# An AdaLN and LoRA-expert layer on one core: one low-part piece moved in VectorE's order of the first pair

## The chip, the cores and the metric

One Trainium2 chip, one of its cores. The metric is device time in microseconds (us) of one execution of the program. Each kernel is run several times; the median is compared. One further execution is recorded by the hardware profiler, and all durations and instants below come from it.

## The reference

The input x is 32 x 64 x 1024 (f32). A small network turns a 32 x 128 condition into softmax weights over 8 kernels of 64 x 64; their mix multiplies each sample of x from the left and adds a mixed bias. The result h (2048 tokens of 1024) goes through a linear layer and a two-of-eight gated LoRA, and x is added:

```python
att = softmax(gelu(gelu(cond @ W0 + b0) @ W1 + b1) @ W2 + b2)
h = einsum('boi,bih->boh', einsum('bk,koi->boi', att, weight), x) + (att @ bias_k)[:, :, None]
gates = top-2 of softmax(h @ gate_W.T), made to sum to 1
out = x + h @ W_base.T + einsum(einsum(h, A) * gates * 2.0, B)
```

## The kernel before

The 2048 tokens are 16 tiles of 128 rows (two samples each). As the mix acts on rows and the linear layers on columns, the kernel first multiplies x by all weights (gate, A and W_base side by side, 1096 columns in three groups g of 364, 366 and 366), giving z, and then mixes z with a block-diagonal 128 x 128 matrix per tile, giving o. LoRA's part is added into the same PSUM banks.

Every f32 operand is kept as a high part (rounded to the fp32r type) and a low part (the rest), and each product is three matmuls: high by high, high by low, low by high. ScalarE makes a high part by a copy, VectorE then the low part by a subtraction. Names: `*_high` on ScalarE, `*_low` on VectorE.

Tiles 0 to 3 are done one by one. From tile 4 on the tiles go in **pairs** (tiles 2j and 2j + 1, j = 2 to 7; the first pair has q = 0), and column groups 1 and 2 of a pair are made with fewer products, from sums and differences of halves of x (`ss_add`, `ss_high`, `ss_low`, numbers 1 to 4, tiles s_raw, s_hi, s_lo) and of weight pieces (`t_sum`, `t_high`, `t_low`, numbers 1 to 4, two halves each). Piece 3 of these is written in place over weights of the last group, so that its low part is in w_lo. A page's row of L831 with w_lo is thus `t_low(3, ...)`.

The order of the work is written out by hand, for each engine by itself, in a function `pair` (VectorE L1063, ScalarE L631, TensorE L1386), and semaphores join them. An engine's queue is in order. In the first pair the following matter:

- VectorE (L1081 to L1112): z's low part of the even tile, its block parts, the third tile's outputs, low parts of the second and first sums, `t_low(3, 0)` and `t_low(3, 1)` (L831), tile 5's block parts (`bb_low`, L996, two of 64 x 64), the low part of z of tile 5, group 0 (`zz_low`, L976, from s_ps), then the third sum (`ss_add`, L985), `u_step` (L1061), its low part (`ss_low`, L989), and the fourth sum. Then come the gating of both tiles (`gating2`, L1007), the steps u3 and c22 (L1061), z's low part of group 1 (L976) and the rest.
- TensorE (L1420 to L1460): a product into bank_a, `mixed` of tile 4 (L1377 to L1379), the product of the second sum, `mixed(bank_f0, 1, 0, NO * q + 2)` of tile 5 into t_ps, the product of the first sum into s_ps, that of the third sum with group 2's weights (w_hi, w_lo), the second half of bank_a's, two transposes for LoRA (L1445), the product with t_4, `mixed`, LoRA's matmuls and the product of the fourth sum. The next pair begins with `z_zero` (L1341 to L1343) and a `mixed` that needs z's low part of group 2 of the pair before.
- ScalarE (L664 to L695): block high parts, a copy of bank_a (L671), z's high part of tile 5 (L607), high parts of the third and fourth sums (L611), the exponentials (L681), z's high part of group 1 (after bank_a's second product), copies of the transposes, and the next pair's x (L615).

What TensorE waits for round the change:

```python
pe.wait_ge(bb_lo, 4 * q + 4)                 # mixed(bank_f0, 1, 0, NO * q + 2):
pe.wait_ge(zz_hi, n); pe.wait_ge(zz_lo, n)
...
pe.wait_ge(u_done, NU * q + 1)               # product(bank_b, s_part(3), w_part(2, 0)):
pe.wait_ge(s_lo_ready, NS * q + 3)
pe.wait_ge(t_lo_ready, 8)                    # first pair only
...
pe.wait_ge(u_done, NU * q + 2)               # product(bank_b, x_part(1, 1), t_part(4))
```

ScalarE waits for `t_lo_ready` 8 as well, ahead of the third sum's high part in the first pair.

Of the kernel before, what the change touches and what calls it, by code (L numbers as in the profile page):

```python
# [74 lines left out]
def build(nc, x, xt, wext, wn, bt, small, out):  # L75
# [3 lines left out]
    with ExitStack() as ctx:  # L79
# [209 lines left out]
        def piece(w, n):  # L289
            g, q = n // PER_G, n % PER_G  # L290
            at = KC * FIRST[g] + q * PC * WIDTH[g]
            return w[:, at:at + PC * WIDTH[g]]
# [13 lines left out]
        def z_cols(z, g):  # L306
            return z[:, FIRST[g]:FIRST[g] + WIDTH[g]]
# [399 lines left out]
        def _(dve):  # L707
# [95 lines left out]
            def add_out(j, parity, dst=None):  # L803

                t = 2 * j + parity
                dst = out_sb[:, parity, :] if dst is None else dst
                dve.wait_ge(xn_loaded[parity], (j + 1) * 16)
                if t == 3:
                    dve.wait_ge(out_stored[1], 16)
                for g in range(G):  # L810
                    cols = slice(OUT0[g], OUT0[g] + OUTN[g])
                    dve.wait_ge(main_done, G * t + g + 1)
                    nc.vector.tensor_tensor(dst[:, cols], o_ps[g][:, SKIP[g]:SKIP[g] + OUTN[g]],
                                            x_nat[:, parity, cols], ALU.add).then_inc(evacuated, 1)
# [11 lines left out]
            def t_low(n, h):  # L826
                dve.wait_ge(t_hi_ready, {1: 0, 2: 2, 4: 4, 3: 6}[n] + h + 1)
                hi, lo = (t_hi[n], t_lo[n]) if n != 3 else (w_hi, w_lo)
                at = slice(h * 2 * WB, (h + 1) * 2 * WB) if n != 3 else slice(KC * FIRST[2] + h * 2 * WB,
                                                                            KC * FIRST[2] + (h + 1) * 2 * WB)  # L830
                nc.vector.tensor_tensor(lo[:, at], piece(w_raw, T_RAW[n] + h), hi[:, at].bitcast(F32),  # L831
                                        ALU.subtract).then_inc(t_lo_ready, 1)

            def xx_low(n, parity):
                dve.wait_ge(xx_hi, n)
                nc.vector.tensor_tensor(xt_lo[:, parity, :], xt_raw[:, parity, :],  # L836
                                        xt_hi[:, parity, :].bitcast(F32), ALU.subtract).then_inc(xx_lo, 1)
# [135 lines left out]
            def zz_low(n, src, g):  # L973

                dve.wait_ge(zz_hi, n)
                nc.vector.tensor_tensor(z_cols(z_lo, g), src, z_cols(z_hi, g).bitcast(F32),  # L976
                                        ALU.subtract).then_inc(zz_lo, 1)

            def ss_add(q, n):

                a, b, op = {1: (xt_raw[:, 1, 0:D // 2], xt_raw[:, 1, D // 2:D], ALU.add),
                            2: (s_raw[1][:, :], xt_raw[:, 0, 0:D // 2], ALU.subtract),
                            3: (xt_raw[:, 0, 0:D // 2], xt_raw[:, 1, 0:D // 2], ALU.subtract),
                            4: (xt_raw[:, 0, D // 2:D], s_raw[0][:, :], ALU.subtract)}[n]
                nc.vector.tensor_tensor(s_raw[n % 2 if n != 4 else 1][:, :], a, b, op).then_inc(s_added, 1)  # L985
# [6 lines left out]
            def bb_low(q, t, parity):  # L992
                dve.wait_ge(bb_hi, 4 * q + 2 * parity + 2)
                for s in range(2):
                    rows = slice(CH * s, CH * (s + 1))
                    nc.vector.tensor_tensor(blk_lo[rows, parity, rows],  # L996
                                            agg[rows, bass.ds(t, 1), :].rearrange("p t c -> p (t c)"),
                                            blk_hi[rows, parity, rows].bitcast(F32),
                                            ALU.subtract).then_inc(bb_lo, 1)
# [60 lines left out]
            def u_step(out, a, b):  # L1060
                nc.vector.tensor_tensor(out[:, :], a[:, :], b[:, 0:WB], ALU.add).then_inc(u_done, 1)  # L1061

            def pair(j, first=False, last=False):  # L1063
                q = j - J0
                if first:
                    t_low(4, 0)
                    t_low(4, 1)
                else:
                    dve.wait_ge(p_done, NP * q)
                    u_step(u2, u2, bank_c)  # L1070
                    xx_low(2 * q + 1, 1)
                    zz_low(NO * q - 1, u2[:, :], 2)
                    dve.wait_ge(s_lo_ready, NS * q)
                if first:
                    dve.wait_ge(t_lo_ready, 2)
                dve.wait_ge(xt_loaded[0], 16 * j)
                dve.wait_ge(xt_loaded[1], 16 * j)
                ss_add(q, 1)
                dve.wait_ge(s_added, NS * q + 1)
                ss_add(q, 2)  # L1080
                zz_low(1 if first else NO * q, bank_z[:, 0:WIDTH[0]], 0)  # L1081
                if first:
                    bb_low(q, 2 * j, 0)
                    add_out(J0 - 1, 1)
                    ss_low(q, 2)
                    ss_low(q, 1)
                    t_low(3, 0)
                    t_low(3, 1)
                    bb_low(q, 2 * j + 1, 1)
                    zz_low(NO * q + 2, bank_c[:, 0:WIDTH[0]], 0)  # L1090
                else:
                    empty(NO * q - 3, o_ps[2], 0, 2)
                    bb_low(q, 2 * j, 0)
                    zz_low(NO * q + 1, c22[:, :], 2)
                    dve.wait_ge(xn_loaded[1], 16 * j)
                    dve.wait_ge(out_stored[1], 16 * (j - 1))
                    empty(NO * q - 2, bank_f0, 1, 0)
                    empty(NO * q - 1, o_ps[1], 1, 1)
                    ss_low(q, 1)
                    ss_low(q, 2)  # L1100
                dve.wait_ge(s_lo_ready, NS * q + 2)
                ss_add(q, 3)
                if not first:
                    empty(NO * q, o_ps[2], 1, 2)
                    bb_low(q, 2 * j + 1, 1)
                if first:
                    dve.wait_ge(p_done, 2)
                    dve.wait_ge(p1_copied, 1)
                    u_step(u2, u2, bank_b)
                ss_low(q, 3)  # L1110
                dve.wait_ge(s_lo_ready, NS * q + 3)
                ss_add(q, 4)  # L1112
                if not first and not last:
                    mix_product(2 * j + 2)
                if not first:
                    ss_low(q, 4)
                    if not last:
                        mix_sum(2 * j + 2)
                    zz_low(NO * q + 2, bank_c[:, 0:WIDTH[0]], 0)
                if not first:  # L1120
                    dve.wait_ge(p_done, NP * q + 2)
                    dve.wait_ge(p1_copied, q + 1)
                    u_step(u2, u2, bank_b)
                gating2(q, j, first)
                dve.wait_ge(p_done, NP * q + 4)
                dve.wait_ge(u_done, NU * q + 1)
                u_step(u3, u2, bank_b)
                dve.wait_ge(u_done, NU * q + 2)
                u_step(c22, u3, bank_c)
                if last:  # L1130
                    dve.wait_ge(last_hi, 1)
                    nc.vector.tensor_tensor(zl_lo[:, :], c22[:, :], zl_hi[:, :].bitcast(F32),
                                            ALU.subtract).then_inc(last_lo, 1)
                if not first and not last:
                    mix_product(2 * j + 3)
                zz_low(NO * q + 3, bank_a[:, 0:WB], 1)
                if first:
                    ss_low(q, 4)
                    mix_kernels(2 * j + 2)
                elif not last:  # L1140
                    mix_sum(2 * j + 3)
                if not last:
                    xx_low(2 * q + 2, 0)
                dve.wait_ge(p_done, NP * q + 6)
                dve.wait_ge(u_done, NU * q + 3)
                u_step(u3, u2, bank_b)
                dve.wait_ge(xn_loaded[0], 16 * (j + 1))
                dve.wait_ge(out_stored[0], 16 * j)
                empty(NO * q + 1, o_ps[0], 0, 0)
                empty(NO * q + 2, o_ps[1], 0, 1)  # L1150
                zz_low(NO * q + 4, u3[:, :], 1)
                if first:
                    mix_kernels(2 * j + 3)
# [363 lines left out]
```

## Time and profile before

| | us |
|---|---|
| median of 3 runs | 237.66 (237.49 to 237.70) |
| the profiled execution's own time | 237.16 |
| its span, first to last instruction | 235.4 |
| TensorE busy (matmul) | 230.7, 98% |
| VectorE busy | 193.6, 82% |
| ScalarE busy | 98.1, 42% |
| GpSimd busy | 3.2, 1% |
| granted TensorE clock, mean | 1.00 |

The engines are PE (TensorE, PEld its weight loads), DVE (VectorE), ACT (ScalarE), POOL (GpSimd) and SP (SyncE, which issues the DMAs). Instants count from the first instruction of the span. L and a number is a line of the kernel. A busy TensorE isn't TensorE at its peak: matmuls overlap, so the distance from one start to the next says more than a duration, and so it is with VectorE, whose next instruction often starts before the one ahead has ended.

### The profile page before, as it was taken

The numbers are of one execution on the slowest core, as the hardware profiler recorded it, in microseconds if no ns is written. First come the engines' busy times: TensorE is split into PE (matmuls) and PEld (weight loads), VectorE is DVE, ScalarE is ACT, GpSimd is POOL, SyncE is SP. The second block draws the span as 40 slices with busy tenths as digits, with TensorE's granted clock in tenths as the row PEclk, the third lists the DMA queues.
The fourth block names the chain that finished last, engine by engine and source line by source line (L and its number), as shares of the span: only waits on it lengthen the run. The fifth ranks groups of instructions, "written<-read, shape, count | busy, mean of one in ns | idle before, by whom it ended". The sixth has DMA issues, their size and how long they took to land.

```text
span 235.4 us, 4143 instructions
## 1 busy us (share of the span) xinstructions
PE 230.7 (98%) x1360; PEld 226.8 (96%) x1360; DVE 193.6 (82%) x469; ACT 98.1 (42%) x219; POOL 3.2 (1%) x20
## 2 busy tenths in 40 slices
PE   8999999999999999999999999999999999999994
PEld 5999999999999999999999999999999999999993
DVE  3889888999999989998787777797787967785754
ACT  2595299664264234432344306433244413452120
POOL 5000000000000000000000000000000000000000
PEclk9999999999999999999999999999999999999999
DMA  6999969224720550086004720068002740055013
GB/s 179 388 404 311 409 228 333 105 92 179 264 95 0 180 178 3 1 284 253 0 1 177 250 109 0 0 244 291 0 0 88 269 178 0 3 180 178 3 55 124
DMA packets 12381, 35.53 MB, mean 151 GB/s; under 512 B 2608, under 2 KB 3024, under 8 KB 12368
## 3 DMA queue, kind: packets, MB, share of 16 engines
q1 hardware_dynamic: 12368, 35.37, 41.9%
q8 instruction: 7, 0.11, 0.2%
q14 instruction: 6, 0.05, 0.1%
HBM read 26.93 MB, written 8.39 MB: 150 GB/s over the span
## 4 chain that ended last, share of the span: by engine, by line
PE 76%; DVE 12%; SPq 3%; ACT 3%; issue 2%; DMA 2%; POOL 0%; ACTq 0%; POOLq 0%
PE z_ps L1365 8%; PE z_ps L1367 8%; PE z_ps L1366 8%; PE s_ps L1365 3%; PE s_ps L1366 3%; PE s_ps L1367 3%; PE z_ps L1342 3%; PE s_ps L1342 3%; PE z_ps L1341 3%; PE z_ps L1343 3%; PE s_ps L1341 3%; PE s_ps L1343 3%; PE o_ps L1377 2%; PE o_ps L1378 2%; PE o_ps L1208 2%
## 5 line engine op out<-in xcount | busy, mean ns | idle before, releaser
L611 ACT ACTIVATE s_hi<-s_raw 128x512 fp32r<-128x512 f32 x24 | 15.0, 628 | 23.3 <-DVE s_raw L985 23.1
L1184 PE MATMUL z_ps<-w_hi,xt_hi 128*128 128x366 f32 (+1 forms) x72 | 23.9, 332 | 0.0
L1186 PE MATMUL z_ps<-w_hi,xt_lo 128*128 128x366 f32 (+1 forms) x72 | 23.7, 330 | 0.0
L1185 PE MATMUL z_ps<-w_lo,xt_hi 128*128 128x366 f32 (+1 forms) x72 | 23.7, 329 | 0.0
L989 DVE TENSOR_TENSOR s_lo<-s_raw,s_hi 128x512 fp32r<-128x512 f32 x24 | 16.0, 688 | 1.6 <-ACT s_hi L611 1.0
L1061 DVE TENSOR_TENSOR u<-u,z_ps 128x366 f32<-128x366 f32 x18 | 9.6, 534 | 9.3 <-PE z_ps L1367 9.3
L607 ACT ACTIVATE z_hi<-z_ps 128x364 fp32r<-128x364 f32 (+1 forms) x12 | 5.7, 475 | 26.8 <-PE z_ps L1367 21.6
L1341 PE MATMUL z_ps<-w_hi,xt_hi 128*128 128x364 f32 x48 | 15.9, 331 | 0.0
L1342 PE MATMUL z_ps<-w_lo,xt_hi 128*128 128x364 f32 x48 | 15.9, 330 | 0.0
L1367 PE MATMUL z_ps<-w_hi,xt_lo 128*128 128x366 f32 x48 | 15.9, 330 | 0.0
L1342 PE MATMUL s_ps<-w_lo,xt_hi 128*128 128x364 f32 x48 | 15.8, 330 | 0.0
L1343 PE MATMUL z_ps<-w_hi,xt_lo 128*128 128x364 f32 x48 | 15.8, 329 | 0.0
L1366 PE MATMUL z_ps<-w_lo,xt_hi 128*128 128x366 f32 x48 | 15.8, 329 | 0.0
L1341 PE MATMUL s_ps<-w_hi,xt_hi 128*128 128x364 f32 x48 | 15.8, 329 | 0.0
L1365 PE MATMUL z_ps<-w_hi,xt_hi 128*128 128x366 f32 x48 | 15.8, 329 | 0.0
L1343 PE MATMUL s_ps<-w_hi,xt_lo 128*128 128x364 f32 x48 | 15.7, 328 | 0.0
L1004 DVE TENSOR_TENSOR out_sb<-o_ps,x_nat 128x366 f32<-128x366 f32 (+1 forms) x29 | 14.4, 515 | 0.7 <-PE o_ps L1208 0.7
L836 DVE TENSOR_TENSOR xt_lo<-xt_raw,xt_hi 128x1024 fp32r<-128x1024 f32 x11 | 13.4, 1220 | 0.5
L607 ACT ACTIVATE z_hi<-u 128x366 fp32r<-128x366 f32 x12 | 6.1, 512 | 18.2 <-DVE u L1061 18.2
L1185 PEld LDWEIGHTS z_ps<-w_lo,xt_hi 128*128 128x128 f32 x72 | 13.6, 189 | 0.0
L1186 PEld LDWEIGHTS z_ps<-w_hi,xt_lo 128*128 128x128 f32 x72 | 13.6, 189 | 0.0
L1184 PEld LDWEIGHTS z_ps<-w_hi,xt_hi 128*128 128x128 f32 x72 | 13.6, 189 | 0.0
(234 smaller groups left out, 689.1 us busy)
## 6 DMA issues: line engine op xcount, KB each, us to landing
x_nat<-x_in SPq DMA_DIRECT2D x16, 512.0 KB, 4.0
xt_raw<-xt_in SPq DMA_DIRECT2D x14, 512.0 KB, 4.0
out<-out_sb SPq DMA_DIRECT2D x13, 512.0 KB, 2.9
w_nat<-wn_in SPq DMA_DIRECT2D x8, 512.0 KB, 8.4
w_raw<-wext_in SPq DMA_DIRECT2D x8, 366.0 KB, 8.3
w_raw<-wext_in SPq DMA_DIRECT2D x4, 364.0 KB, 5.7
xt_raw<-xt_in SPq DMA_DIRECT2D x4, 256.0 KB, 5.0
out<-out_sb SPq DMA_DIRECT2D x2, 329.0 KB, 2.3
```

Source lines behind the costliest of these rows:

```text
L611: nc.scalar.activation(s_hi[n][:, :], s_raw[n % 2 if n != 4 else 1][:, :], ACT.Copy).then_inc(s_hi_ready, 1)
L989: nc.vector.tensor_tensor(s_lo[n][:, :], s_raw[n % 2 if n != 4 else 1][:, :], s_hi[n][:, :].bitcast(F32), ALU.subtract).then_inc(s_lo_read ...
L1004: nc.vector.tensor_tensor(out_sb[:, parity, cols], bank[:, SKIP[g]:SKIP[g] + OUTN[g]], x_nat[:, parity, cols], ALU.add).then_inc(emptied, 1)
L1184: nc.tensor.matmul(dst, hi, w_cols(w_hi, g, k), start=(k == 0), stop=False)
L1185: nc.tensor.matmul(dst, hi, w_cols(w_lo, g, k), start=False, stop=False)
L1186: last = nc.tensor.matmul(dst, lo, w_cols(w_hi, g, k), start=False, stop=(k == KC - 1))
L1341: nc.tensor.matmul(dst, hi, w_cols(w_hi, 0, k), start=(k == 0), stop=False)
L1342: nc.tensor.matmul(dst, hi, w_cols(w_lo, 0, k), start=False, stop=False)
L1343: mm = nc.tensor.matmul(dst, lo, w_cols(w_hi, 0, k), start=False, stop=(k == KC - 1))
L1365: nc.tensor.matmul(dst, a_hi, c_hi, start=start and k == 0, stop=False, skip_group_check=True)
L1366: nc.tensor.matmul(dst, a_hi, c_lo, start=False, stop=False, skip_group_check=True)
L1367: mm = nc.tensor.matmul(dst, a_lo, c_hi, start=False, stop=k == HK - 1, skip_group_check=True)
```

## The change

In the first pair VectorE does the second half of piece 3's low part after tile 5's block parts and z's low part, no longer before them.

```diff
@@ -1085,9 +1085,9 @@
                     ss_low(q, 2)
                     ss_low(q, 1)
                     t_low(3, 0)
-                    t_low(3, 1)
                     bb_low(q, 2 * j + 1, 1)
                     zz_low(NO * q + 2, bank_c[:, 0:WIDTH[0]], 0)
+                    t_low(3, 1)
                 else:
                     empty(NO * q - 3, o_ps[2], 0, 2)
                     bb_low(q, 2 * j, 0)
```

## Rows read from the trace of the kernel before

**Rows 1.** Waits of TensorE, whole span: total us, times, longest.

```profile
PE t_ps L1377 <- DVE z_lo L976: 0.2, 1, 0.2
```

**Rows 2.** Timeline of TensorE round that wait: start, duration, what.

```profile
79.81 0.33 PE L1366 MATMUL z_ps<-t_lo,s_hi 128*128 128x366 f32 x1
79.98 0.33 PE L1367 MATMUL z_ps<-t_hi,s_lo 128*128 128x366 f32 x1
80.55 0.41 PE L1377 MATMUL t_ps<-z_hi,blk_hi 128*128 128x364 f32 x1 [0.24 <-DVE z_lo L976]
80.79 0.33 PE L1378 MATMUL t_ps<-z_hi,blk_lo 128*128 128x364 f32 x1
```

**Rows 3.** Timeline of VectorE, 77 to 83 us.

```profile
77.71 1.75 DVE L831 TENSOR_TENSOR w_lo<-w_raw,w_hi 128x732 fp32r<-128x732 f32 x2
79.37 0.46 DVE L996 TENSOR_TENSOR blk_lo<-agg,blk_hi 64x64 fp32r<-64x64 f32 x2
79.86 0.54 DVE L976 TENSOR_TENSOR z_lo<-s_ps,z_hi 128x364 fp32r<-128x364 f32 x1
80.31 0.68 DVE L985 TENSOR_TENSOR s_raw<-xt_raw 128x512 f32<-128x512 f32 x1
...
81.76 0.69 DVE L989 TENSOR_TENSOR s_lo<-s_raw,s_hi 128x512 fp32r<-128x512 f32 x1 [0.31 <-ACT s_hi L611]
```

**Rows 4.** Timeline of ScalarE, 75 to 79 us.

```profile
75.48 0.52 ACT L621 ACTIVATE blk_hi<-agg 64x64 fp32r<-64x64 f32 x2
...
78.38 0.47 ACT L607 ACTIVATE z_hi<-s_ps 128x364 fp32r<-128x364 f32 x1
```

**Rows 5.** Timeline of TensorE at the places where it is next released.

```profile
83.31 0.34 PE L1366 MATMUL z_ps<-w_lo,s_hi 128*128 128x366 f32 x1
...
87.16 0.33 PE L1445 MATMUL z_ps<-ident_r,split 128*128 128x128 f32 x2
...
87.56 0.34 PE L1366 MATMUL z_ps<-t_lo,xt_hi 128*128 128x366 f32 x1
...
96.42 0.33 PE L1343 MATMUL z_ps<-w_hi,xt_lo 128*128 128x364 f32 x1
...
96.92 0.33 PE L1378 MATMUL o_ps<-z_hi,blk_lo 128*128 128x366 f32 x1
```

**Rows 6.** Timeline of VectorE: the gating's last step, and z's low part of group 2.

```profile
86.08 0.29 DVE L1057 TENSOR_TENSOR split<-lora,split 128x128 fp32r<-128x128 f32 x1
...
95.99 0.53 DVE L976 TENSOR_TENSOR z_lo<-u,z_hi 128x366 fp32r<-128x366 f32 x1
```

**Rows 7.** Timeline of VectorE and ScalarE, 86.5 to 88 us.

```profile
86.28 0.53 DVE L1061 TENSOR_TENSOR u<-u,z_ps 128x366 f32<-128x366 f32 x1
...
86.85 0.54 DVE L1061 TENSOR_TENSOR c<-u,s_ps 128x366 f32<-128x366 f32 x1
...
87.36 0.48 ACT L607 ACTIVATE z_hi<-z_ps 128x366 fp32r<-128x366 f32 x1 [2.94 <-PE z_ps L1367]
...
87.87 0.54 DVE L976 TENSOR_TENSOR z_lo<-z_ps,z_hi 128x366 fp32r<-128x366 f32 x1 [0.49 <-ACT z_hi L607]
```

**Rows 8.** All waits of VectorE, 76 to 98 us.

```profile
DVE z_lo L976 <- ACT z_hi L607: 0.5, 1, 0.5
DVE s_lo L989 <- ACT s_hi L611: 0.3, 1, 0.3
```

**Rows 9.** Load of the next x: issue and landing; ScalarE's first use of it.

```profile
L315 SPq DMA_DIRECT2D xt_raw<-xt_in x1: 346/346/346, 83.2 to 83.2; - x1
DMA to landing us min/median/max: 3.8/3.8/3.8
...
88.05 1.06 ACT L615 ACTIVATE xt_hi<-xt_raw 128x1024 fp32r<-128x1024 f32 x1
```

**Rows 10.** Busy time, steady part: us, PE, PEld, DVE, ACT, POOL, PEclk, DMA share, GB/s.

```profile
97.00:230.00 133.00, 133.00 (x803) 133.00 (x802) 104.65 (x265) 47.39 (x114) 0.00 (x0) 1.00 0.32 114
```

**Rows 11.** Waits from 98 to 230 us, VectorE for z's high part.

```profile
DVE z_lo L976 <- ACT z_hi L607: 9.8, 14, 1.1
```

## The prediction

> **What bounds the kernel now.** I read the views in this order: the page's busy shares, the waits of TensorE, the timeline round its one late wait, the timelines of VectorE and ScalarE there, and then the points after it at which TensorE could be held again. TensorE is busy for 98% of the span. Behind its start-up wait it has one wait that the list counts [rows 1]: L1377 into t_ps, which is `mixed(bank_f0, 1, 0, ...)` of the first pair, waits 0.2 us for VectorE's z_lo (L976). The timeline shows what this costs in full [rows 2]. Matmuls start every 0.17 us (79.81, 79.98). The next two would start at 80.15 and 80.32; they start at 80.55 and 80.79, so from the second on all is **0.47 us** late (the first one after a stall takes 0.24 until the next starts, so the listed 0.2 is less than the loss). The z_lo it waits for ends at 79.86 + 0.54 = 80.40 [rows 3], so the second matmul starts 0.39 behind the release.
>
> VectorE is in its own way there: it does both t_low(3) pieces (77.71, 1.75 us for two), then tile 5's block parts (79.37), then z's low part (79.86), then the third sum's addition (80.31), without a break [rows 3]. What the last two of these need was there before: ScalarE had the block's high part by 75.48 + 0.52 = 76.00 and z's high part by 78.38 + 0.47 = 78.85 [rows 4].
>
> **The change, part by part.** No instruction is added or taken away; SyncE's and GpSimd's queues are not touched, and what moves issues no DMA. In VectorE's order one t_low piece goes behind the block parts and z_lo.
>
> Spacings: one t_low takes (79.37 - 77.71) / 2 = 0.83 until the next starts, the two block parts 79.86 - 79.37 = 0.49, z_lo 80.31 - 79.86 = 0.45 [rows 3]. New order: t_low(3, 0) at 77.71, block parts at 78.54, z_lo at 79.03 to 79.57, t_low(3, 1) at 79.48, the addition at 79.48 + 0.83 = 80.31, where it was. z's high part is there 0.18 before z_lo wants it (78.85 against 79.03) [rows 4].
>
> TensorE needs z_lo by 80.32 - 0.39 = 79.93 if it is not to stall; it has it at 79.57. **The stall goes: -0.47.** The piece that is now later ends at 79.48 + 0.92 = 80.40. Its readers are TensorE's product with w_lo (83.31 is its second matmul) and ScalarE's third s_hi, which waits for the addition at 80.31 to 80.99 anyway. Cost 0, covered by that addition; uncovered it would be the part beyond 80.99.
>
> One pair of neighbours is not in the trace of before: z_lo and then t_low. If t_low starts as the addition does behind z_lo, it costs 0. If it waits for z_lo to be all done (0.54 + 0.03 in place of 0.45, the 0.03 as between the block parts' end, 79.83, and z_lo [rows 3]) it costs 0.12, and every later VectorE instruction is late by it. I take 0, as its nearest row is z_lo followed by the addition, which has the same partitions. The Trainium skill (VectorE: DVE Perf Modes, Two Vector instructions with no wait between them) has a rule for it: an instruction is held until all earlier ones have finished when its inputs or its output start in another quadrant of partitions than those of the one before. By that rule the second block part and z_lo are held in both orders and t_low in neither, which gives a sum of -0.47, while the row-bound with a held t_low gives -0.35.
>
> **What is late next.** Three places decide how much of the 0.47 comes through.
> (a) The product with the third sum: its s_lo ends at 81.76 + 0.69 = 82.45 [rows 3] and does not move, since it hangs on the addition at 80.31. With 0.39 the second matmul can start at 82.84; TensorE wants it at 83.31 - 0.47 = 82.84 [rows 5]. Margin 0.00, which I price at 0.01, with 0 and 0.05 as bounds.
> (b) The transposes need the gating's last step, 86.08 + 0.29 = 86.37 [rows 6]. They start at 87.16 [rows 5], now 86.70; with the second matmul 0.39 behind a release and 0.17 behind the first, the release is wanted 0.22 before that, at 86.48: in time by 0.11, so 0. The product behind them needs u3, 86.28 + 0.53 = 86.81 [rows 7]; VectorE's gating has no wait on TensorE that binds, so this doesn't move. 86.81 + 0.39 = 87.20 against the wanted 87.56 - 0.47 = 87.09 [rows 5]: 0.11 late. TensorE is then only 0.36 ahead.
> (c) At the start of the next pair TensorE was already held a little: behind 96.42 the second matmul of `mixed` would start at 96.76 and starts at 96.92, 0.16 late, as z_lo ends at 95.99 + 0.53 = 96.52 (0.40 before it) [rows 5, 6]. So the 0.11 of (b) is paid out of these 0.16 if VectorE's chain comes earlier. It does: ScalarE's z_hi at 87.36 follows TensorE's product, and VectorE had 0.49 idle for it before 87.87 [rows 7, 8]. With TensorE 0.46 earlier, z_lo starts at 87.41, just behind the c step (86.85 + 0.54 = 87.39). From there to 96.52 VectorE has no wait [rows 8], so z_lo ends at 96.06, and the second matmul starts at 96.46 in place of 96.92: **-0.46**. The load that ScalarE's next instruction but one reads was issued at 83.2 and landed 3.8 later, at 87.0; ScalarE reads it at 88.05, now at 87.6 [rows 9]: covered.
>
> From 97 to 230 us TensorE is busy for 133.00 of 133.00, at granted clock 1.00, its higher level, 2.4 GHz [rows 10]; all else there follows it, so a lead at 97 reaches the end. **Sum -0.46**: the profiled execution of 237.16 becomes 236.70. The median of the runs shown is 237.66, 0.50 above that execution; I put the same 0.46 under it: **237.20**. A measurement of this kernel can tell about 0.2% from no change, that is 0.48 us: my forecast lies right at this bound.
>
> **Rivals.**
> 1. *Only part comes through.* t_low is held (-0.35), or (a) costs its 0.05, or more as the s_hi between varies. For it: the margin at (a) is nil. Against it: the same in-order engine gave such spacings throughout. About -0.3: 237.35. Chance 0.15.
> 2. *The lead is lost*, as another chain from before (VectorE's start of the next pair) holds TensorE at its old time: 237.65. For it: VectorE had no wait from 87.87 to 96.52, so if its lead isn't passed on by ScalarE at 87.36, (c) keeps the old time. Against it: the 0.49 idle [rows 8]. Chance 0.07. That the change doesn't do what it says would look the same; the rows leave no room for it, as the waits are met in time.
> 3. *Slower.* z_lo now stands ahead of t_low(3, 1) and of the third sum, so if ScalarE's z_hi comes later than in this trace, all of VectorE behind it waits. This decides from z_hi ending 0.18 later (79.03) on; the gain is eaten at 0.18 + 0.46. VectorE's longest such wait for z_hi in the steady part is 1.1 us [rows 11]; one of that length here, ended by z_hi, gives -0.46 + 1.1 = +0.64: 238.3. Against it: z_hi hangs on a TensorE matmul that had no wait before it. Chance 0.05.
> 4. *More than the sum*, both TensorE stalls gone (0.47 + 0.16 = 0.63): 237.03. It needs VectorE to gain more than its idle time of 0.49, which the c step forbids. Chance 0.04.
>
> **The numbers.** The forecast keeps 0.69. Runs shown differ by 0.2 us, so an outcome round -0.46 falls on either side of the bound of 0.48: I give 0.34 to faster and 0.35 to no difference. With rival 4, faster is 0.38; with rivals 1 and 2, same is 0.57; slower 0.05. The range takes the forecast with 0.2 to 0.25 on its lower side and rival 1 and most of rival 2 on the upper: 236.95 to 237.6.
>
> **What would show it.** In the changed profile, TensorE's wait at L1377 for z_lo near 80 us is gone; z_lo starts near 79.03; the addition still starts near 80.31; small gaps of about 0.1 stand near 87 us; the gap at the next pair's first L1377 is about 0.1 and not 0.16; VectorE's idle 0.49 before 87.87 is gone; TensorE is without gaps from 97 us on. Wrong it is if the addition starts later than 80.35, if the stall stays or comes back before the third sum's product, or if `mixed` near 96.5 starts where it did.

## The result and the profile after

| | before | after |
|---|---|---|
| median of 10 runs each, us | 237.51 (237.04 to 237.70) | 237.01 (236.52 to 237.25) |
| ratio after / before | | 0.9974, interval 0.9963 to 0.9986 |
| profiled execution, us | 237.16 | 237.25 |
| its span, us | 235.4 | 235.5 |

The changed kernel is faster, by 0.50 us in the medians and by 0.26% (0.14 to 0.37%, or 0.3 to 0.9 us) in the ratio. (The ratio isn't the quotient of the two medians, which is 0.9979 here; in the sets below the two differ by up to 0.0008.) I had forecast 0.46 us but had put most of the chance on a difference too small to tell. The profiled execution shows no gain at all, so first the page's total must be taken apart.

TensorE's waits in the trace of after (total us, times, longest):

```profile
PE t_ps L1259 <- POOL ones_r L436: 1.1, 1, 1.1
PE o_ps L1273 <- DVE w_hi L888: 0.7, 1, 0.7
PE t_ps L1224 <- DVE lora_split L800: 0.4, 1, 0.4
```

The wait of [rows 1] is gone. Two others are there that the trace of before didn't list: one for VectorE's high part of the first weights, and one for the gating of tile 3 near 66 us. Ahead of the latter VectorE itself waits for the row sums' DMA, for 0.8 us in this execution and 0.2 in that of before:

```profile
DVE out_sb L817 <- DMA w_sum<-row_sums: 0.8, 1, 0.8
```

All of this lies ahead of the place that the change touches. The timeline of VectorE at that place (start, duration, what), and ScalarE's high part for z of group 1:

```profile
78.47 0.91 DVE L831 TENSOR_TENSOR w_lo<-w_raw,w_hi 128x732 fp32r<-128x732 f32 x1
79.30 0.46 DVE L996 TENSOR_TENSOR blk_lo<-agg,blk_hi 64x64 fp32r<-64x64 f32 x2
79.80 0.54 DVE L976 TENSOR_TENSOR z_lo<-s_ps,z_hi 128x364 fp32r<-128x364 f32 x1
80.25 0.91 DVE L831 TENSOR_TENSOR w_lo<-w_raw,w_hi 128x732 fp32r<-128x732 f32 x1
81.08 0.69 DVE L985 TENSOR_TENSOR s_raw<-xt_raw 128x512 f32<-128x512 f32 x1
...
82.52 0.69 DVE L989 TENSOR_TENSOR s_lo<-s_raw,s_hi 128x512 fp32r<-128x512 f32 x1 [0.31 <-ACT s_hi L611]
...
87.06 0.53 DVE L1061 TENSOR_TENSOR u<-u,z_ps 128x366 f32<-128x366 f32 x1
87.62 0.54 DVE L1061 TENSOR_TENSOR c<-u,s_ps 128x366 f32<-128x366 f32 x1
87.63 0.48 ACT L607 ACTIVATE z_hi<-z_ps 128x366 fp32r<-128x366 f32 x1 [2.44 <-PE z_ps L1367]
88.14 0.54 DVE L976 TENSOR_TENSOR z_lo<-z_ps,z_hi 128x366 fp32r<-128x366 f32 x1
...
96.27 0.53 DVE L976 TENSOR_TENSOR z_lo<-u,z_hi 128x366 fp32r<-128x366 f32 x1
```

t_low(3, 0) starts 0.76 later than before (78.47 against 77.71), so 0.76 has to be taken off VectorE's instants to compare them with the old ones. The spacings are those of [rows 3] in the new order: 0.83, 0.50, 0.45, 0.83. z_lo is at 79.80 - 0.76 = 79.04 of the old scale, the addition at 80.32. From z_lo of group 1 (88.14, without the idle 0.49 of [rows 7]) VectorE is only 0.27 behind the old instants, so it has gained 0.49.

TensorE at the places of [rows 2, 5]:

```profile
80.72 0.33 PE L1367 MATMUL z_ps<-t_hi,s_lo 128*128 128x366 f32 x1
80.89 0.33 PE L1377 MATMUL t_ps<-z_hi,blk_hi 128*128 128x364 f32 x1
81.06 0.33 PE L1378 MATMUL t_ps<-z_hi,blk_lo 128*128 128x364 f32 x1
...
83.25 0.33 PE L1367 MATMUL s_ps<-t_hi,s_lo 128*128 128x366 f32 x1
83.58 0.33 PE L1366 MATMUL z_ps<-w_lo,s_hi 128*128 128x366 f32 x1
...
87.43 0.34 PE L1445 MATMUL z_ps<-ident_r,split 128*128 128x128 f32 x2
87.64 0.43 PE L1365 MATMUL z_ps<-t_hi,xt_hi 128*128 128x366 f32 x1
87.91 0.33 PE L1366 MATMUL z_ps<-t_lo,xt_hi 128*128 128x366 f32 x1
...
96.75 0.33 PE L1343 MATMUL z_ps<-w_hi,xt_lo 128*128 128x364 f32 x1
96.94 0.41 PE L1377 MATMUL o_ps<-z_hi,blk_hi 128*128 128x366 f32 x1
97.19 0.33 PE L1378 MATMUL o_ps<-z_hi,blk_lo 128*128 128x366 f32 x1
```

From the last matmul ahead of `mixed` to the second matmul of the next pair's `mixed` it was 96.92 - 79.98 = 16.94 us and is 97.19 - 80.72 = 16.47: **0.47 less**. Behind that, TensorE and its weight loads are busy without a break, as before [rows 10]:

```profile
97.00:230.00 133.00, 133.00 (x802) 133.00 (x802) 104.67 (x265) 47.19 (x113) 0.00 (x0) 1.00 0.32 114
```

I use this way of reading for all experiments: three matmuls of TensorE found in each trace, and the distances between them. M1 is the second matmul of tile 3's first z group (group 0, L1185, 51.50 in the trace of before), M2 the L1367 at 79.98, M3 the L1378 at 96.92.

| kernel | M1 | M2 | M3 | M1 to M2 | M2 to M3 | ratio of the timed runs |
|---|---|---|---|---|---|---|
| before | 51.50 | 79.98 | 96.92 | 28.48 | 16.94 | |
| control (before again) | 51.61 | 80.29 | 97.23 | 28.68 | 16.94 | 1.0001 (0.9992 to 1.0010) |
| block_only | 51.83 | 80.30 | 97.24 | 28.47 | 16.94 | 1.0009 (0.9995 to 1.0022) |
| both_late | 51.36 | 79.84 | 96.94 | 28.48 | 17.10 | 1.0013 (1.0004 to 1.0022) |
| z_first | 51.84 | 80.26 | 97.06 | 28.42 | 16.80 | 0.9987 (0.9972 to 1.0003) |
| after | 51.75 | 80.72 | 97.19 | 28.97 | 16.47 | 0.9974 (0.9963 to 0.9986) |
| again (the change) | 51.94 | 80.53 | 97.00 | 28.59 | 16.47 | 0.9978 (0.9969 to 0.9987) |
| change_again (the change) | 51.28 | 80.01 | 96.48 | 28.73 | 16.47 | 0.9969 (0.9954 to 0.9984) |
| mix_later | 51.24 | 79.74 | 96.09 | 28.50 | 16.35 | 0.9968 (0.9952 to 0.9984) |
| sums_late_before | 51.61 | 79.89 | 96.71 | 28.28 | 16.82 | 0.9980 (0.9970 to 0.9990) |
| sums_late | 51.31 | 79.59 | 96.04 | 28.28 | 16.45 | 0.9969 (0.9954 to 0.9983) |
| both_moves | 52.90 | 81.17 | 97.46 | 28.27 | 16.29 | 0.9947 (0.9926 to 0.9968) |

In the profiled execution of after, TensorE lost 0.49 between M1 and M2 against that of before and was 0.25 late at M1 already: that ate the 0.47. The loss from M1 to M2 goes with VectorE's wait for the row sums, whatever the order of the first pair: where that wait was 0.2 us, M1 to M2 took 28.42 and 28.48; at 0.4 us 28.59, at 0.5 us 28.68 and 28.73, at 0.8 us 28.97. And from M3 to the last matmul it is 134.81 to 134.85 us in all twelve traces, so what was won or lost at M3 reaches the end as it is.

### The profile page after: what moved, and what is told of

Its sections match the earlier page's. It is cut to its first block, busy times and chain, and to the rows that moved or that the text cites. A ratio compares the mean times of both kernels' runs of the same rounds, so it can differ in the third digit from the quotient of the medians.

```text
span 235.5 us, 4143 instructions
## 1 busy us (share of the span) xinstructions
PE 230.0 (98%) x1360; PEld 226.3 (96%) x1360; DVE 193.4 (82%) x469; ACT 98.0 (42%) x219; POOL 3.4 (1%) x20
## 4 chain that ended last, share of the span: by engine, by line
PE 79%; DVE 7%; DMA 4%; SPq 4%; ACT 3%; issue 1%; ACTq 0%
PE z_ps L1365 9%; PE z_ps L1367 9%; PE z_ps L1366 9%; PE s_ps L1365 3%; PE z_ps L1341 3%; PE s_ps L1342 3%; PE z_ps L1342 3%; PE s_ps L1367 3%; PE s_ps L1366 3%; PE z_ps L1343 3%; PE s_ps L1341 3%; PE s_ps L1343 3%; DMA xt_raw<-xt_in 3%; PE o_ps L1208 2%; PE o_ps L1207 2%; PE o_ps L1377 2%
## 5 line engine op out<-in xcount | busy, mean ns | idle before, releaser
L1185 PE MATMUL z_ps<-w_lo,xt_hi 128*128 128x366 f32 (+1 forms) x72 | 23.7, 329 | 0.0
L1367 PE MATMUL z_ps<-w_hi,xt_lo 128*128 128x366 f32 x48 | 15.9, 330 | 0.0
L1185 PEld LDWEIGHTS z_ps<-w_lo,xt_hi 128*128 128x128 f32 x72 | 13.6, 189 | 0.0
```

The lines of the kernel that those rows point to most:

```text
L1185: nc.tensor.matmul(dst, hi, w_cols(w_lo, g, k), start=False, stop=False)
L1367: mm = nc.tensor.matmul(dst, a_lo, c_hi, start=False, stop=k == HK - 1, skip_group_check=True)
```

## The experiments

**again** and **control**: the changed kernel and the kernel before once more, no edit.

> The changed kernel once more, timed on a chip shared with the next three. Theory A (TensorE's stall at mixed of tile 5 is gone, and VectorE's idle 0.49 us before z's low part of group 1 is used up, so both engines are ahead by about 0.5): 0.50 us under the kernel before, ratio 0.9979. Theory B (the true gain is the 0.46 or less of the sum and the rest is scatter of the runs): 0.4 us or less. In the profile by either: mixed's wait gone, TensorE without gaps from 97 us on.

> The kernel before against itself, to see how far a ratio of such runs lies from 1 by scatter alone. Both theories: 1.0000, within 0.001. If it is off by more than 0.001, a gain of 0.2% can't be told from scatter by one set of runs. I also look at VectorE's wait for the spread row sums near 60 us (0.2 us in the trace of before, 0.8 in the trace of after): if the runs differ there, that is where the scatter comes from.

Measured: 236.94 against 237.28 us (ratio 0.9978; by the medians 0.34 and not the 0.50 expected), and 237.31 against 237.28 (1.0001). The control's interval says that a ratio can be read to about 0.001 here. M2 to M3 is 16.47 and 16.94, as in the first pair of traces. VectorE's wait for the row sums was 0.4 and 0.5 us, in between the 0.2 and 0.8 of the first two traces, so it moves from run to run in the same kernel.

**block_only**: only the block parts go ahead.

```diff
                     t_low(3, 0)
-                    t_low(3, 1)
                     bb_low(q, 2 * j + 1, 1)
+                    t_low(3, 1)
                     zz_low(NO * q + 2, bank_c[:, 0:WIDTH[0]], 0)
```

> Tile 5's block parts alone go ahead of t_low(3, 1); z's low part stays behind both. Theory A: z's low part starts at 79.86 as before (times on the scale of the trace of before), TensorE keeps its stall of 0.47, and the time is that of before, ratio 1.000. Rival (the block parts' own wait or their being held behind a 128-partition instruction counts): a part of the gain, 0.1 us or more, is there already.

Measured: 1.0009, M2 to M3 16.94, with VectorE so:

```profile
78.04 0.92 DVE L831 TENSOR_TENSOR w_lo<-w_raw,w_hi 128x732 fp32r<-128x732 f32 x1
78.87 0.47 DVE L996 TENSOR_TENSOR blk_lo<-agg,blk_hi 64x64 fp32r<-64x64 f32 x2
79.37 0.92 DVE L831 TENSOR_TENSOR w_lo<-w_raw,w_hi 128x732 fp32r<-128x732 f32 x1
80.21 0.53 DVE L976 TENSOR_TENSOR z_lo<-s_ps,z_hi 128x364 fp32r<-128x364 f32 x1
```

z_lo is where it was (M2 - 0.09 here, M2 - 0.12 in [rows 2, 3]) and TensorE loses the same. The whole gain lies in z_lo's place.

**both_late**: both t_low pieces go behind z_lo.

```diff
-                    t_low(3, 0)
                     bb_low(q, 2 * j + 1, 1)
                     zz_low(NO * q + 2, bank_c[:, 0:WIDTH[0]], 0)
+                    t_low(3, 0)
                     t_low(3, 1)
```

> Both t_low(3) pieces go behind z's low part: TensorE gets z's low part earlier still, but VectorE would want it at 78.20 while ScalarE has the high part only at 78.85, so VectorE idles about 0.68 us and all of it behind is 0.68 late. Theory A (what VectorE does behind it sets TensorE's later starts): TensorE has no stall at mixed, but is held at the third sum's product and at u3, and is about 0.2 us behind the kernel before at 97 us: 0.2 over before, ratio 1.001, 0.7 over the changed kernel. Rival (only TensorE's wait for z's low part counts, VectorE has slack behind it): as the changed kernel, 0.5 under before.

Measured: 237.44 us, ratio 1.0013, M2 to M3 17.10, that is 0.16 over before. VectorE waits 0.70 us for z's high part, and the addition comes late:

```profile
77.58 0.47 DVE L996 TENSOR_TENSOR blk_lo<-agg,blk_hi 64x64 fp32r<-64x64 f32 x2
78.75 0.54 DVE L976 TENSOR_TENSOR z_lo<-s_ps,z_hi 128x364 fp32r<-128x364 f32 x1 [0.70 <-ACT z_hi L607]
79.21 1.74 DVE L831 TENSOR_TENSOR w_lo<-w_raw,w_hi 128x732 fp32r<-128x732 f32 x2
80.86 0.69 DVE L985 TENSOR_TENSOR s_raw<-xt_raw 128x512 f32<-128x512 f32 x1
...
82.31 0.69 DVE L989 TENSOR_TENSOR s_lo<-s_raw,s_hi 128x512 fp32r<-128x512 f32 x1 [0.31 <-ACT s_hi L611]
```

TensorE has no stall at `mixed`, but it stands before the third sum's product, the place (a) of the prediction:

```profile
82.36 0.32 PE L1367 MATMUL s_ps<-t_hi,s_lo 128*128 128x366 f32 x1
83.10 0.40 PE L1365 MATMUL z_ps<-w_hi,s_hi 128*128 128x366 f32 x1 [0.42 <-issue]
83.35 0.33 PE L1366 MATMUL z_ps<-w_lo,s_hi 128*128 128x366 f32 x1
```

The list names no releaser for this stall ("issue"). The last thing that the product needs by these rows is the third sum's s_lo, which ends at 82.31 + 0.69 = 83.00, 0.35 before the second matmul.

So the mechanism of the third rival, VectorE held by z's high part, is real: with one step more of the same move it decides. The slack in front of it was the 0.18 us of [rows 3, 4].

**z_first**: z_lo ahead of the block parts.

```diff
                     t_low(3, 0)
-                    bb_low(q, 2 * j + 1, 1)
                     zz_low(NO * q + 2, bank_c[:, 0:WIDTH[0]], 0)
+                    bb_low(q, 2 * j + 1, 1)
                     t_low(3, 1)
```

> t_low(3, 0), z's low part, block parts, t_low(3, 1): z's low part would be wanted by VectorE at 78.54 and has its high part at 78.85, so VectorE idles 0.34 us and all of it behind is 0.34 late, while TensorE's stall at mixed is gone (both are done by 79.79, it needs them by 79.93). Theory A (VectorE's place sets what comes through at 97 us): -0.17 against before, ratio 0.9993, between the changed kernel and the kernel before. Rival (only TensorE's wait counts): as the changed kernel, 0.5 under before.

Measured: 237.15 against 237.34 us, ratio 0.9987 (0.9972 to 1.0003), by itself unclear; but M2 to M3 is 16.80, 0.14 under before, where 0.17 was expected and the rival wanted 0.5. VectorE's rows have the wait:

```profile
78.01 0.91 DVE L831 TENSOR_TENSOR w_lo<-w_raw,w_hi 128x732 fp32r<-128x732 f32 x1
79.18 0.54 DVE L976 TENSOR_TENSOR z_lo<-s_ps,z_hi 128x364 fp32r<-128x364 f32 x1 [0.25 <-ACT z_hi L607]
```

z_lo starts 79.18 - 78.01 = 1.17 behind t_low and not 0.83, so VectorE is 0.34 late, as worked out (the listed 0.25 counts only from t_low's end). TensorE is held in front of the third sum's product here too: its second matmul comes 0.31 behind cadence.

Together the four orders give -0.47, -0.14, 0 and +0.16 us at M3, against -0.46, -0.17, 0 and +0.2 worked out. Three of the four are free of TensorE's stall at `mixed` (the changed kernel, z_first, both_late), yet they end 0.63 us apart. What comes through is set by how late VectorE is behind it: in all of these traces, M3 starts 0.39 to 0.40 us after the end of z's low part of group 2.

**mix_later**: VectorE's second pair is written out ahead of the loop and takes over tile 7's mixing kernels.

```diff
+                if second:
+                    mix_kernels(2 * j + 1)
                 zz_low(1 if first else NO * q, bank_z[:, 0:WIDTH[0]], 0)
...
-                if first:
-                    mix_kernels(2 * j + 3)
...
             pair(J0, first=True)
-            with dve.Fori(J0 + 1, PAIRS - 1) as j:
+            pair(J0 + 1, second=True)
+            with dve.Fori(J0 + 2, PAIRS - 1) as j:
                 pair(j)
```

> On top of the change, VectorE does tile 7's mixing kernels (L747 and L753, 1.3 us) in the second pair, where it has idle time, and no longer between z's low parts of the first. What still holds TensorE at the next pair's first mixed (0.08 us or so over its cadence in the trace of after) is then gone. Theory A: TensorE gets 0.58 us ahead of the kernel before at 97 us (0.41 behind the product with t_4, and 0.17 that the old stall at 96.7 had), 0.1 more than the change: 0.55 to 0.6 under before. Rival (the second pair has no room for it): TensorE gets gaps between 98 and 112 us, time as the changed kernel or above.

Measured: ratio 0.9968, 236.54 against 237.34 us. M2 to M3 is 16.35, 0.59 under before (0.58 expected) and 0.12 under the change. The timed runs gave more, 0.80, but their interval (0.4 to 1.1 us) takes in the 0.59. VectorE's second pair outside the loop, without the moved kernels, was not run by itself. TensorE has no wait near the pair's start nor in the second pair; the matmuls there follow in cadence (lines are one higher in this kernel):

```profile
95.75 0.34 PE L1344 MATMUL z_ps<-w_hi,xt_lo 128*128 128x364 f32 x1
95.92 0.33 PE L1378 MATMUL o_ps<-z_hi,blk_hi 128*128 128x366 f32 x1
96.09 0.34 PE L1379 MATMUL o_ps<-z_hi,blk_lo 128*128 128x366 f32 x1
```

**sums_late** and **sums_late_before**: tile 4's low part of x ahead of the wait for the row sums, on the changed kernel and on the one before.

```diff
                 add_out(1, 0, out_mid)
+                x_low_next(4, 0)
                 dve.wait_ge(sums_shared, 16)
                 late_bias(1)
                 late_bias(0)
-                x_low_next(4, 0)
```

> On top of the change, VectorE does tile 4's low part of x (1.2 us) before it waits for the spread row sums, so that their DMA lands behind other work. In the traces VectorE waited 0.25 to 0.77 us for it, and TensorE lost 0.08 to 0.5 us at the transpose near 66 us. Theory A: that wait and that loss go, VectorE comes to 80 us with 0.25 or more in hand, and the gaps at 87.6 and 96.9 us go too: 0.7 to 0.9 under before, ratio 0.997 or lower, and the runs scatter less than the 0.7 us of before. Rival (scatter comes from the first 20 us, the wait is hidden): as the changed kernel, 0.5 under.

> The same move in the kernel before, without the change. Theory A (the stall at mixed is VectorE's being late by its own chain, so what VectorE gains ahead of 80 us shortens it): VectorE gains 0.25 us or more, the stall shrinks from 0.47 by about 0.2, and the time is 0.25 to 0.4 under before. The change then brings less on top of it (0.3 to 0.5, the difference to the run with both). Rival (the stall hangs on something else, ScalarE's z_hi or the block parts): the stall stays at 0.47.

Measured: ratios 0.9969 and 0.9980 (236.49 and 236.90 against 237.34 us). The second is 0.44 us under before, a little more than the 0.25 to 0.4 expected; from M1 to M3 it is 0.32. M1 to M2 is 28.28 in both, where it lay between 28.42 and 28.97 in all kernels with the wait: that wait cost TensorE 0.14 to 0.69 us, differently in each execution. In the kernel before, VectorE's lead shortens the stall at `mixed`, as expected, but by 0.12 and not 0.2:

```profile
79.89 0.33 PE L1367 MATMUL z_ps<-t_hi,s_lo 128*128 128x366 f32 x1
80.33 0.41 PE L1377 MATMUL t_ps<-z_hi,blk_hi 128*128 128x364 f32 x1
80.58 0.33 PE L1378 MATMUL t_ps<-z_hi,blk_lo 128*128 128x364 f32 x1
```

(80.58 - 79.89 = 0.69, against 0.81 in [rows 2]). TensorE gains by the move too, so VectorE's lead over it grew only from 79.98 - 77.71 = 2.27 to 2.40 (its first t_low starts at 77.49). On top of it the change is worth 16.82 - 16.45 = 0.37 and no longer 0.47. One part of the expectation for sums_late missed: the gap at the next pair's `mixed` did not go. It grew back to its old 0.17 (matmuls at 95.54 and 96.04, cadence would give 95.87):

```profile
95.54 0.33 PE L1343 MATMUL z_ps<-w_hi,xt_lo 128*128 128x364 f32 x1
95.80 0.41 PE L1377 MATMUL o_ps<-z_hi,blk_hi 128*128 128x366 f32 x1
96.04 0.33 PE L1378 MATMUL o_ps<-z_hi,blk_lo 128*128 128x366 f32 x1
```

VectorE can't use a lead there, since z_lo of group 1 waits for TensorE's product again; behind it its own chain is too long by that much. Nor did the scatter become clearly smaller: one of the 12 runs was at 238.16, the others lay between 236.23 and 236.76.

**both_moves**: the change with both, and **change_again**: the change alone beside it.

> The change with both further moves (tile 4's low part ahead of the wait for the row sums, tile 7's mixing kernels in the second pair). With the sums' move alone TensorE was 0.69 us ahead between 60 and 97 us and still had the stall of 0.17 at the next pair's first mixed. Theory A (that stall is VectorE's chain from z's low part of group 1 on, which the mixing kernels lengthen by 1.3 us): the stall is gone as well, TensorE 0.86 ahead at 97 us and without a gap from 60 us on, time 0.85 to 0.9 under before, ratio 0.9963. Rival (the two moves win the same time twice): 0.7 under before, as with either alone.

> The changed kernel on the same chip as the run with both further moves. As in the run before of the same kernel: 0.47 us ahead between 79.6 and 97 us in the profile, ratio 0.998 (0.5 under before). If the local lead is again 0.47 while the ratio differs by over 0.0005, the first 66 us make the difference, not the change.

Measured: both_moves 236.46 us against 237.53 of the kernel before, ratio 0.9947; change_again 236.84 us, 0.9969. M2 to M3 is 16.29 (0.65 under before) and M1 to M3 44.56 against 45.42, 0.86 under, as worked out (and 1.06 under the control's 45.62, whose wait for the row sums was longer). TensorE and its weight loads have no gap from 60 us on:

```profile
60.00:98.00 38.00, 38.00 (x231) 38.00 (x230) 36.78 (x85) 15.72 (x34) 0.00 (x0) 1.00 0.32 112
```

TensorE's busy time (38.00, x231) alone wouldn't show this: in sums_late, with its gap of 0.17, it is 38.00 too, and only the weight loads' 37.78 tells.

The interval of both_moves (0.9926 to 0.9968) takes in the expected 0.9963. It is the fastest of the kernels here by its median, but the intervals of it and of mix_later and sums_late overlap. Its profiled execution was at M1 1.40 us later than that of before, so the profile's total (237.68) alone would have called it slower. change_again has 16.47 a third time, while its ratio is 0.0009 under that of again: that difference isn't the change's, and the two intervals overlap.

## Why the prediction was right or wrong

**The call was wrong. The mechanism was right, with one price of it off, and the price put on the scatter of the runs was wrong.** I gave 0.57 to "within 0.2%", and the kernel came out measurably faster, by 0.26%. The time of 237.20 is 0.19 above the measured 237.01 and inside the range. Of these 0.19, 0.15 are the base, as three runs of the kernel before had a median of 237.66 and the ten runs 237.51; 0.04 is the gain (0.46 against 0.50).

- *The stall at mixed, -0.47.* It went: M2 to the second matmul of `mixed` is 80.79 - 79.98 = 0.81 before and 81.06 - 80.72 = 0.34 after, 0.47 less.
- *VectorE's order costs nothing, the addition stays.* Right, 80.32 of the old scale against 80.31. The pair that the trace of before didn't have, z_lo and then t_low, starts 80.25 - 79.80 = 0.45 apart, as the unheld spacing I took. With this the rule of the Trainium skill (VectorE: DVE Perf Modes, Two Vector instructions with no wait between them) agrees: t_low is not held behind z_lo. In block_only, where by the rule it is held behind the second block part, it starts at 79.37, 0.03 after that part's end (78.87 + 0.47 = 79.34), while behind z_lo it starts 0.09 before z_lo's end (80.25 against 80.34).
- *(a), the third sum's product, 0.01 with bounds 0 and 0.05.* It cost nothing: s_lo ends at 82.52 + 0.69 = 83.21, and the second matmul comes in cadence at 83.58, 0.37 later. The 0.39 behind a release, taken from the stall at `mixed`, was too much for this product. Where it is held, in both_late and z_first, its second matmul comes 0.34 to 0.35 behind s_lo's end, so the margin was about 0.03 and not nil.
- *(b), u3.* 0.11 worked out. The transposes are at 87.43 against 87.16, 0.27 behind, and the product's second matmul at 87.91 against 87.56, 0.35 behind: it cost 0.08. The same price was off: u3 ends at 87.06 + 0.53 = 87.59, and the second matmul comes 0.32 behind it. Why it is 0.39 at `mixed` and less at these two products stays open.
- *(c), the next pair.* Right: the 0.08 came back there (97.19 against 96.92, 0.27 behind), out of the old stall of 0.16. Counted from M2, ScalarE's z_hi starts at 87.63 - 80.72 = 6.91 and not at 87.36 - 79.98 = 7.38, so 0.47 earlier. VectorE's chain follows it to the end of z's low part of group 2 (96.27 + 0.53 = 96.80), and the second matmul comes 0.39 behind that. (VectorE's own gain reads 0.48 to 0.49, as it was 0.76 behind the old instants at t_low and TensorE 0.74.)
- *The sum.* 0.46 was forecast and 0.47 comes through at M3 in three traces of the changed kernel. The difference of 0.01 is what (a) was priced at.
- *The step that failed* is the price put on the scatter: "a measurement of this kernel can tell about 0.2% from no change, that is 0.48 us". No row stood behind it, and the chances hang on it. The forecast's own 0.69 was cut in halves there (0.34 and 0.35), and rivals 1 and 2 made it 0.57 for "no difference". The runs showed a finer measure: the half widths of the intervals of the three sets are 0.0012, 0.0009 and 0.0015, that is 0.2 to 0.36 us, and all three sets exclude 1. A gain of 0.46 us lies clear of that, so by the sum itself "faster" should have had the greater chance. On which side of 0.2% the ratio then falls is a matter of luck: 0.47 us is 0.0020, and the three sets gave 0.9974, 0.9978 and 0.9969.
- *Rivals.* The first (only part comes through) and the second (lead lost) did not happen: M2 to M3 is 0.47 shorter in all three traces. The third (slower) did not happen, as z's high part was there in time; its mechanism acts in z_first and both_late, where z_lo is wanted earlier still. The fourth (both stalls gone) doesn't come with the change, and does come with mix_later.

The ratios lie 0.0026, 0.0022 and 0.0031 below 1, where 0.47 us would give 0.0020. No gain beyond 0.47 is shown by that, as all three intervals take in 0.9980. The traces have no place for one either: ahead of M2 the order is the old one in all that TensorE waits for, and behind M3 the distances agree to 0.04. The first 51 us and the wait for the row sums differ between executions by up to 1.7 and 0.6 us in the traces, which is room enough for such scatter.

## What to carry to other kernels

When one engine waits for a second that is busy without a break, and the second holds the first again later, moving work behind the awaited step wins at most about what the second engine has of idle time in between. Look for that idle time first (0.49 us here, 0.47 won), and then for the consumer with the smallest margin. Price a stall by the second matmul behind it, not by the listed idle time (0.24 listed, 0.47 paid), and take the price from a stall of the same kind. Take what a measurement can tell from the intervals of its runs, too, and not as a round figure. And where a change is worth a few tenths, compare the distance between two instructions around it in each trace; the total of a single profiled execution pointed the wrong way more than once here.

## What the runs showed of the hardware

A stalled TensorE group pays beyond its wait. At `mixed`, z_lo ended at 80.40, the first matmul came 0.15 later and the second 0.39 later, where cadence has 0.17 between them. At the next pair's `mixed` (z_lo's end at 96.52) the second came 0.40 later, and 0.39 after the change (96.80). At the products with a third sum and with t_4 it was 0.32 to 0.35, in six traces in which they were held. VectorE's t_low starts 0.09 us before z_lo has ended, but 0.03 us after the end of a block part. The wait for one 0.5 MB broadcast load of 4 KB of row sums moved between 0.2 and 0.8 us in executions of kernels that are the same up to there, and TensorE's place at 51 us between 51.24 and 52.90.
